# Head values in front of head 0's transposes and of head 2's scores, head 4's rows in front of head 1's scores, head 0 normalised between head 2's sine products

## The chip, the cores and the metric

The kernel runs as one program on the 8 cores of one Trainium2 chip. Each core has a tensor engine (PE), VectorE (DVE), ScalarE (ACT), GpSimd (POOL) and SyncE (SP), which issues most loads. Every engine works through its own list of instructions in order, and waits on semaphores that other engines raise. The metric is the time of the slowest core in microseconds (us), lower is better.

## The reference

A decoder block over `x` (4 x 256 x 128) with a context of 4 x 512 x 128, each part followed by a layer norm without weights:

```python
x = _layernorm(x + _L0_attn_ref(x, wq, wk, wv, wo))          # 8 heads of 128, rotary, causal
x = _layernorm(x + _L0_xattn_ref(x, ctx_1024, cos, sin, ...)) # 16 heads of 64, 512 keys, scores clipped
x = _layernorm(x + _L0_ffn_ref(x, ...))                       # causal attention, 16 heads of 8, then 8 experts, top 2
```

The first of them is the one that matters here:

```python
q = rope(einsum('bim,mhd->bhid', x, wq)); k = rope(einsum('bim,mhd->bhid', x, wk))
v = einsum('bim,mhd->bhid', x, wv)
s = einsum('bhid,bhjd->bhij', q, k) / 128, masked where i < j
p = softmax(s);  o = einsum('bhij,bhjd->bhid', p, v);  return einsum('bhid,hdm->bim', o, wo)
```

## The kernel before

A pair of cores shares one batch entry, and each core computes 128 of its 256 tokens; in the attention stage it holds queries and keys of all 256 in two token tiles. All is fp32, with the products of the cross attention's keys and values made of three passes over high and low parts.

**The attention stage.** For each head u of 8: `head_rows` (L483) multiplies the head's weights with the tokens, which gives rows of queries and keys in a bank of PSUM. DVE makes the rotary products from them: a cosine product over all 128 partitions (L999), and two sine products (L1004), each of 64 partitions, which read the other half. POOL adds the two (L1225, semaphore `a_sum`). `head_scores` (L463, L464) multiplies queries and keys. DVE masks and takes the maximum (L988), ACT the exponential (L833), DVE the reciprocal of the sum (L1013) and the division (L1018, semaphore `a_prob`). PE transposes the probabilities (L507), ACT copies them (L848), and PE multiplies them with the head's values (L517), adding all heads in one bank.

Wv and Wo are combined for each head ahead of time: `value_output_weights` (L451) makes the product of four heads, ACT copies it to `wvo` (L812), `head_values(g, t)` (L472) multiplies token tile t with it, and ACT copies the result (L816). All three use one bank, so each waits for the copy of the one before.

**Between the heads** PE works on the cross attention's keys and values: `kv_tile` (L110 to L112) needs the context's high and low parts and those of a quarter of the weights. The high part is a cast on ACT (`high_xw`, L794), the low part a subtraction on POOL (L1234), and a result is copied by ACT (`kv_out`, L802, L804) or rotated by DVE. POOL also does the rotary work of key groups 0 and 1.

**The order is written out by hand.** Each engine has a loop over steps k, with the heads' parts shifted against each other: at step k PE does the scores of head k-1, the transposes of head k-3 and the values product of head k-4, and tables such as `ROWS`, `KV_MID` and `KV_END` say at which step other pieces come. There is no scheduler behind it. On PE the rows of heads 0 to 3 stand before the loop, those of head 4 at the end of step 2, those of 5, 6 and 7 at the head of steps 4, 5 and 6.

Behind the last head comes a layer norm, whose power (-1/2) is POOL's (L269), followed on POOL by six sums that finish the rotated keys (L1203, L1205); the scores of the cross attention (L576) need the keys of their group.

**Loads.** SP issues them in a fixed order; the weights of heads 4 and 5, which `head_rows(4)` waits for (`in_aw3`), come with the ninth load, the second one of L373, behind 512 KB of value and output weights and 256 KB of the cross attention's.

Of the kernel before, what the change touches and what calls it, by code (L numbers as in the profile page):

```python
# [26 lines left out]
ALU = mybir.AluOpType  # L27
# [4 lines left out]
P = 128  # L32
D = 128
B, S = 4, 256
# [41 lines left out]
def wait(eng, sem, n):  # L76

    if n > 0:
        eng.wait_ge(sem, n)
# [13 lines left out]
def build(nc, ctx, a, out):  # L93
# [268 lines left out]
    with nc.Block() as block:  # L362
# [52 lines left out]
        def _(pe):  # L415
# [51 lines left out]
            def head_values(g, t):  # L467

                pe.wait_ge(a_wv, g + 1)
                wait(pe, a_vsb, 2 * g + t)  # L470
                ts = slice(t * P, (t + 1) * P)
                pe.matmul(bank(WV), xT[:, ts], wvo[:], start=True, stop=True).then_inc(a_V, 1)  # L472
# [23 lines left out]
            for k in range(1, AH + 4):  # L496
                if k == 1:
                    head_scores(0)
                    value_output_weights(0)
                if k in ROWS:  # L500
                    head_rows(ROWS[k])
                u = k - 3
                if 0 <= u < AH:
                    pe.wait_ge(a_prob, 2 * u + 2)
                    wait(pe, a_pT, u)
                    for j in range(3):
                        last = pe.transpose(PS[:, PT, j * P:(j + 1) * P],  # L507
                                            prob[:, u % 2, j * P:(j + 1) * P], ident)
                    last.then_inc(a_PT, 1)
                u = k - 4  # L510
                if 0 <= u < AH:
                    pe.wait_ge(a_pT, u + 1)
                    pe.wait_ge(a_rot, 3)
                    pe.wait_ge(a_vsb, 2 * (u // 4) + 2)
                    hs = slice(u * D, (u + 1) * D)
                    for j, (i, t) in enumerate(((0, 0), (0, 1), (1, 1))):
                        last = pe.matmul(PS[:, YB, i * D:(i + 1) * D], pT[:, u % 2, j * P:(j + 1) * P],  # L517
                                         v_sb[:, t, hs], start=(u == 0 and j == 0),
                                         stop=(u == AH - 1 and j > 0), skip_group_check=True)
                    last.then_inc(a_PV, 1)  # L520
                if k in (3, 6, 7):
                    head_values(k // 6, k % 6 % 3)
                if k in KV_MID:
                    kv_tile(KV_MID[k])
                u = k - 1
                if 1 <= u < AH:
                    head_scores(u)
                if k == 2:
                    head_rows(4)
                if k == 3:  # L530
                    head_values(0, 1)
                if k == 4:
                    value_output_weights(1)
                if k in KV_END:
                    kv_tile(KV_END[k])
# [246 lines left out]
        def _(act):  # L782
# [53 lines left out]
                       .then_inc(a_exp, 1)  # L836

            head_exp(0)
            high_xw(0)
            for k in range(2, AH + 3):  # L840
                u = k - 2
                if 1 <= u < AH:
                    head_exp(u)
                u = k - 3
                if 0 <= u < AH:
                    act.wait_ge(a_PT, u + 1)
                    wait(act, a_PV, u - 1)
                    act.copy(pT[:, u % 2, :], PS[:, PT, 0:3 * P]).then_inc(a_pT, 1)  # L848
                if k == 4:
                    wvo_copy(1)  # L850
                if k in (3, 6, 7):
                    value_copy(k // 6, k % 6 % 3)
                if k == 2:
                    wvo_copy(0)
                if k in KV_MID:
                    kv_out(KV_MID[k])
                if k == 3:
                    value_copy(0, 1)
                if k in KV_END:
                    kv_out(KV_END[k])  # L860
                if xw_step(k) is not None:
                    high_xw(xw_step(k))
# [99 lines left out]
        def _(dve):  # L962
# [15 lines left out]
            ln_stats(dve, ln_c, ctx_tok)  # L978
            dve.wait_ge(ln_c.stats, CT)
            dve.tensor_scalar(c_mean[:], ln_c.mv[:, :, 0], -1.0, None, ALU.mult).then_inc(c_neg, 1)  # L980
            for k in range(AH + 3):
                u = k - 2
                if 0 <= u < AH:
                    dve.wait_ge(a_S, u + 1)
                    s = bank(SB + u % 2)
                    dve.wait_ge(in_const, 16)
                    for i, w in enumerate((S, P)):
                        last = dve.tensor_tensor_reduce(s[:, S * i:S * i + w], s[:, S * i:S * i + w],  # L988
                                                        const[:, C_MASK:C_MASK + w], -1.0, FAR, ALU.add, ALU.min,
                                                        nmax[:, u % 2, i:i + 1])  # L990
                    last.then_inc(a_max, 1)
                u = k
                if u < AH:
                    dve.wait_ge(a_qk, u + 1)
                    dve.wait_ge(in_cos, 16)
                    wait(dve, a_S, u - 1)
                    raw = bank(ROWS_BANK[u])
                    both = "p (w n) -> p w n"
                    dve.tensor_tensor(rot[:, u % 2, 0, :].rearrange(both, w=2), raw.rearrange(both, w=2),  # L999
                                      a_rope[:, 0, :].unsqueeze(1).to_broadcast([P, 2, S]), ALU.mult)  # L1000
                    dve.wait_ge(in_sin, 16)
                    for r in range(2):
                        to, fr = slice(64 * r, 64 * r + 64), slice(64 - 64 * r, 128 - 64 * r)
                        last = dve.tensor_tensor(rot[to, u % 2, 1, :].rearrange(both, w=2),  # L1004
                                                 raw[fr, :].rearrange(both, w=2),
                                                 a_rope[fr, 1, :].unsqueeze(1).to_broadcast([64, 2, S]), ALU.mult)
                    last.then_inc(a_rot, 1)
                if k == AH + 1:
                    key_products(2, 0)
                u = k - 2  # L1010
                if 0 <= u < AH:
                    dve.wait_ge(a_exp, 2 * u + 2)
                    dve.reciprocal(rden[:, u % 2, :], den[:, u % 2, :]).then_inc(a_rden, 1)  # L1013
                    dve.wait_ge(a_rden, u + 1)
                    wait(dve, a_PT, u - 1)
                    for i in range(2):
                        cols = slice(S * i, S + P * i)
                        dve.tensor_scalar(prob[:, u % 2, cols], PS[:, SB + u % 2, cols], rden[:, u % 2, i:i + 1],  # L1018
                                          None, ALU.mult).then_inc(a_prob, 1)
                if k == AH + 2:  # L1020
                    key_products(2, 1)

# [373 lines left out]
```

## Time and profile before

| | |
|---|---|
| median of 3 runs (137.08 to 152.33) | 137.12 us |
| the profiled execution | 137.19 us |
| its span, core 1, the slowest | 135.4 us |
| spans of the eight cores | 134.3 to 135.4 us |
| mean granted clock of TensorE, core 1 and the others | 0.993 and 0.997 to 1.000 |
| busy share of the span: PE, DVE, ACT, POOL | 93%, 65%, 52%, 59% |
| the attention stage on core 1: PE busy from 17 to 44 us | 26.97 of 27 us |

A span runs from the first to the last instruction of a core. The busy share is a mean over stages with different limits, so for a change in one stage the rows of that stage are read: what each engine waited for, and which wait ended last.

### The profile page before, as it was taken

What the parts mean: (1) busy time and instruction counts of PE and PEld (TensorE: products, weight loads), DVE (VectorE), ACT (ScalarE), POOL (GpSimd) and SP (SyncE); (2) the same over time, 40 slices, a digit from 0 to 9 for tenths busy, and PEclk for the clock granted to TensorE, in tenths of its full rate; (3) what the DMA queues carried; (4) which work ended last, traced back from release to release, by engine and by line L of the source; (5) the groups of instructions that cost most, each with busy time, mean ns of one, the idle gap of its engine ahead of it and who ended that gap; (6) DMA issues with size and microseconds to landing.
All of it is one profiled execution on the core that took longest, in us unless ns stands there. A gap on an engine that the chain in (4) does not pass through costs nothing.

```text
span 135.4 us, 3088 instructions; the slowest of 8 cores (134.3 to 135.4 us)
## 1 busy us (share of the span) xinstructions
PE 125.4 (93%) x1152; PEld 89.8 (66%) x1152; DVE 88.5 (65%) x229; ACT 69.9 (52%) x173; POOL 79.4 (59%) x86
## 2 busy tenths in 40 slices
PE   6999699999999998999999999989889999999980
PEld 2377468997788667567757756645655665699970
DVE  0349999989797746427868867664289872376331
ACT  3042768674873628553452550500398975377640
POOL 3305955999999798899699699934303421020001
PEclk9999999999999999999999999999999999999997
DMA  4999999920000699950000000000000000000000
GB/s 111 170 240 293 304 281 333 293 79 0 2 2 5 192 236 300 315 207 0 5 0 5 0 5 0 0 5 0 0 2 0 0 5 0 0 7 0 0 0 19
DMA packets 5342, 11.56 MB, mean 85 GB/s; under 512 B 848, under 2 KB 2256, under 8 KB 5328
## 3 DMA queue, kind: packets, MB, share of 16 engines
q1 hardware_dynamic: 4896, 10.85, 27.2%
q10 hardware_dynamic: 432, 0.52, 1.7%
q8 instruction: 9, 0.15, 0.5%
q14 instruction: 5, 0.04, 0.1%
HBM read 11.31 MB, written 0.07 MB: 84 GB/s over the span
## 4 chain that ended last, share of the span: by engine, by line
PE 62%; DVE 13%; issue 12%; POOL 8%; ACT 3%; POOLq 0%; DVEq 0%; ACTq 0%
PE PS L576 7%; PE PS L117 7%; PE PS L619 7%; PE PS L483 5%; PE PS L517 4%; DVE xrd L1045 4%; PE PS L691 4%; PE PS L632 3%; POOL kT L1205 3%; POOL kT L1203 3%; PE PS L472 3%; PE PS L463 2%; PE PS L507 2%; ACT f_hi L911 2%; PE PS L702 2%
## 5 line engine op out<-in xcount | busy, mean ns | idle before, releaser
L890 ACT ACTIVATE arena_x<-PS 128x1024 f32<-128x1024 f32 x16 | 15.5, 1023 | 16.7 <-PE PS L576 16.7
L1041 DVE TENSOR_SCALAR arena_x<-arena_x 128x1024 f32<-128x1024 f32 x16 | 15.3, 977 | 10.6 <-ACT arena_x L890 10.6
L117 PE MATMUL PS<-idle 128*128 128x512 bf16 x51 | 15.9, 448 | 1.3 <-POOL idle L1208 1.3
L576 PE MATMUL PS<-qS,kT 32*128 32x256 f32 x256 | 16.1, 387 | 0.7 <-POOL kT L1205 0.3
L619 PE MATMUL PS<-arena_x,xv 128*32 128x256 f32 x256 | 15.4, 381 | 0.4 <-DVE arena_x L1041 0.4
L576 PEld LDWEIGHTS PS<-qS,kT 32*128 32x128 f32 x256 | 12.6, 184 | 4.2 <-issue 3.1
L1225 POOL TENSOR_TENSOR arena_a<-arena_a 128x512 f32<-128x512 f32 x8 | 10.2, 1280 | 6.7 <-DVE arena_a L1004 6.7
L619 PEld LDWEIGHTS PS<-arena_x,xv 128*32 128x32 f32 x256 | 8.0, 110 | 6.6 <-DVE arena_x L1041 1.2
L958 ACT ACTIVATE k_t<-PS,arena_a 128x128 f32<-128x128 f32 x32 | 9.1, 368 | 5.2 <-PE PS L763 5.2
L1258 POOL TENSOR_TENSOR xs_b<-arena_x 128x512 f32<-128x512 f32 x6 | 9.7, 1629 | 3.5 <-DVE arena_x L1041 3.5
L1258 POOL TENSOR_TENSOR xs<-arena_x 128x512 f32<-128x512 f32 x8 | 11.3, 1434 | 0.6 <-DVE arena_x L1041 0.6
L1004 DVE TENSOR_TENSOR arena_a<-PS,arena_a 64x512 f32<-64x512 f32 x16 | 11.0, 688 | 0.2
L117 PEld LDWEIGHTS PS<-idle 128*128 128x128 bf16 x51 | 5.7, 113 | 7.8 <-issue 3.9
L1045 DVE RECIPROCAL xrd<-PS 128x256 f32<-128x256 f32 x4 | 7.0, 1758 | 4.3 <-PE PS L591 1.8
L763 PE MATMUL PS<-nT,arena_a 128*128 128x128 f32 x64 | 8.6, 278 | 0.0
L1289 POOL TENSOR_TENSOR frc<-fden,minus 128x4 f32<-128x4 f32 x3 | 3.0, 1010 | 9.1 <-ACT arena_x L920 9.1
L776 PE MATMUL PS<-arena_a,k_t 128*128 128x128 f32 x64 | 8.3, 275 | 0.0
L483 PE MATMUL PS<-xT,arena_a 128*128 128x256 f32 x32 | 8.1, 381 | 0.1
L244 POOL TENSOR_TENSOR lno_r<-lno_mv,half 128x1 f32<-128x1 f32 x1 | 0.5, 548 | 12.9 <-DVE lno_mv L234 12.9
L763 PEld LDWEIGHTS PS<-nT,arena_a 128*128 128x128 f32 x64 | 7.8, 192 | 0.4 <-ACT nT L952 0.4
L920 ACT ACTIVATE arena_x<-PS,fmx 128x256 f32<-128x256 f32 x16 | 7.5, 487 | 0.5 <-DVE fmx L1090 0.4
L776 PEld LDWEIGHTS PS<-arena_a,k_t 128*128 128x128 f32 x64 | 7.7, 192 | 0.0
(174 smaller groups left out, 286.3 us busy)
## 6 DMA issues: line engine op xcount, KB each, us to landing
arena_a<-in_experts SPq DMA_DIRECT2D x8, 514.0 KB, 9.7
arena_a<-in_pack SPq DMA_DIRECT2D x2, 512.0 KB, 9.5
arena_x<-in_pack SPq DMA_DIRECT2D x4, 256.0 KB, 11.2
arena_a<-in_pack SPq DMA_DIRECT2D x3, 256.0 KB, 9.2
xwq<-in_pack SPq DMA_DIRECT2D x1, 512.0 KB, 11.9
x_wo<-in_pack SPq DMA_DIRECT2D x1, 512.0 KB, 12.7
f_wqk<-in_pack SPq DMA_DIRECT2D x1, 512.0 KB, 13.0
fc_b<-in_fc_b SPq DMA_DIRECT2D x1, 512.0 KB, 13.5
```

The source lines that it names most:

```text
L117: pe.matmul(o, idle[:, 0:P], idle[:], start=True, stop=True)
L483: last = pe.matmul(PS[:, ROWS_BANK[u], j * S:(j + 1) * S], aw[:, ws], xT[:], start=True, stop=True)
L576: last = pe.matmul(PS[:, SB + i, c * S:(c + 1) * S], kT[r, n, part, ks], qS[r, n % 2, part * S:(part + 1) * S], start=(part == 0), stop=(p ...
L619: last = pe.matmul(PS[32 * i:32 * i + 32, out_bank(n), part * S:(part + 1) * S], xv[:, 2 * j + c, 4 * n + i, part, :], xp[:, s % 2, i, c, ...
L763: last = pe.matmul(PS[:, HB + k % 2, f * P:(f + 1) * P], experts[:, k, W1 + f * P:W1 + (f + 1) * P], nT[:], start=True, stop=True)
L776: last = pe.matmul(PS[:, EB[e % 3], 0:D], hT[:, e % 2, f, :], experts[:, e, W2 + f * D:W2 + (f + 1) * D], start=(f == 0), stop=(f == FT - 1))
L890: act.activation(xp[:, s % 2, 2 * m:2 * m + 2, :, :].rearrange("p i c n -> p (i c n)"), PS[:, SB + 2 * m:SB + 2 * m + 2, :].rearrange("p a ...
L1004: last = dve.tensor_tensor(rot[to, u % 2, 1, :].rearrange(both, w=2), raw[fr, :].rearrange(both, w=2), a_rope[fr, 1, :].unsqueeze(1).to_br ...
L1041: dve.tensor_scalar(p, p, CLIP_LO, CLIP_HI, ALU.max, ALU.min).then_inc(x_clip, 1)
L1045: dve.reciprocal(xrd[:], PS[:, QB, 0:S]).then_inc(x_rd, 1)
L1225: pool.tensor_tensor(rot[:, k % 2, 0, :], rot[:, k % 2, 0, :], rot[:, k % 2, 1, :], ALU.add)\
L1258: pool.tensor_tensor(to, xp[:, s % 2, hs, 0, :], xp[:, s % 2, hs, 1, :], ALU.add).then_inc(x_s2, 1)
```

## The change

Four moves, on PE, ACT and DVE; no instruction is new or gone.

- On PE, `head_values(0, 0)` comes before head 0's transposes instead of behind them, and `head_values(0, 1)` before head 2's scores instead of behind them.
- On PE, `head_rows(4)` comes before head 1's scores instead of behind them.
- On ACT, the copies `wvo_copy(0)` and `value_copy(0, 0)` come ahead of head 1's exponentials, the first of them also ahead of the cast of the first quarter of the key weights.
- On DVE, head 0's normalisation comes between the two sine products of head 2.

Tensor engine, from head 0's scores to the first key tile, before:

```order
L463 MATMUL PS<-arena_a 128x256
L464 MATMUL PS<-arena_a 128x128
L451 MATMUL PS<-arena_a 128x128 x4
L463 MATMUL PS<-arena_a 128x256
L464 MATMUL PS<-arena_a 128x128
L483 MATMUL PS<-xT,arena_a 128x256 x2
L507 MATMUL PS<-const,arena_a 128x128 x3
L472 MATMUL PS<-wvo,xT 128x512
L110 MATMUL PS<-cT_hi,xw_hi 128x512
L111 MATMUL PS<-cT_lo,xw_hi 128x512
L112 MATMUL PS<-cT_hi,xw_lo 128x512
```

and of the change, up to head 2's scores (L463, L464 scores; L483 rows; L472 values; L507, now L509, transposes; L110 to L112 the key tile):

```order
L451 MATMUL PS<-arena_a 128x128 x4
L483 MATMUL PS<-xT,arena_a 128x256 x2
L463 MATMUL PS<-arena_a 128x256
L464 MATMUL PS<-arena_a 128x128
L472 MATMUL PS<-wvo,xT 128x512
L509 MATMUL PS<-const,arena_a 128x128 x3
L110 MATMUL PS<-cT_hi,xw_hi 128x512
L111 MATMUL PS<-cT_lo,xw_hi 128x512
L112 MATMUL PS<-cT_hi,xw_lo 128x512
L472 MATMUL PS<-wvo,xT 128x512
L463 MATMUL PS<-arena_a 128x256
L464 MATMUL PS<-arena_a 128x128
```

The rows of head 4 now stand ahead of head 1's scores, the first values ahead of the transposes, and the second values ahead of head 2's scores, which in the kernel before follow the key tile directly.

VectorE, at the products of head 2, before (L999 cosine, L1004 sine, L1013 and L1018 normalisation of head 0, L988 maximum of head 1):

```order
L999 TENSOR_TENSOR arena_a<-PS,arena_a 128x512
L1004 TENSOR_TENSOR arena_a<-PS,arena_a 64x512 x2
L1013 RECIPROCAL rden<-den 128x2
L1018 TENSOR_SCALAR arena_a<-PS,rden 128x256
L1018 TENSOR_SCALAR arena_a<-PS,rden 128x128
L988 ISA PS,nmax<-PS,const 128x256
```

and of the change (the same lines, now L1012, L1019, L986, L991, L1001):

```order
L1012 TENSOR_TENSOR arena_a<-PS,arena_a 128x512
L1019 TENSOR_TENSOR arena_a<-PS,arena_a 64x512
L986 RECIPROCAL rden<-den 128x2
L991 TENSOR_SCALAR arena_a<-PS,rden 128x256
L991 TENSOR_SCALAR arena_a<-PS,rden 128x128
L1019 TENSOR_TENSOR arena_a<-PS,arena_a 64x512
L1001 ISA PS,nmax<-PS,const 128x256
```

One of the two sine products moved behind the normalisation.

ScalarE, from head 0's exponentials to the first two key copies, before (L833 exponentials, L794 cast of key weights, L812 copy of combined weights, L848 copy of transposed probabilities, L816 copy of values, L802 copy of a key tile):

```order
L833 ACTIVATE PS,den<-PS,nmax 128x128
L794 CAST xw_hi<-arena_x 128x512
L812 COPY wvo<-PS 128x512
L833 ACTIVATE PS,den<-PS,nmax 128x256
L833 ACTIVATE PS,den<-PS,nmax 128x128
L848 COPY arena_a<-PS 128x384
L816 COPY v_sb<-PS 128x512
L802 COPY kT<-PS 128x512
L816 COPY v_sb<-PS 128x512
L802 COPY kT<-PS 128x512
```

and of the change (L835, L796, L814, L852, L818, L804):

```order
L835 ACTIVATE PS,den<-PS,nmax 128x128
L814 COPY wvo<-PS 128x512
L796 CAST xw_hi<-arena_x 128x512
L818 COPY v_sb<-PS 128x512
L835 ACTIVATE PS,den<-PS,nmax 128x256
L835 ACTIVATE PS,den<-PS,nmax 128x128
L852 COPY arena_a<-PS 128x384
L804 COPY kT<-PS 128x512
L818 COPY v_sb<-PS 128x512
L804 COPY kT<-PS 128x512
```

The cast and the first copy changed places, and the first values' copy moved ahead of head 1's exponentials.

```diff
--- before.py
+++ after.py
@@ -499,6 +499,8 @@
                     value_output_weights(0)
                 if k in ROWS:
                     head_rows(ROWS[k])
+                if k == 3:
+                    head_values(0, 0)
                 u = k - 3
                 if 0 <= u < AH:
                     pe.wait_ge(a_prob, 2 * u + 2)
@@ -518,17 +520,17 @@
                                          v_sb[:, t, hs], start=(u == 0 and j == 0),
                                          stop=(u == AH - 1 and j > 0), skip_group_check=True)
                     last.then_inc(a_PV, 1)
-                if k in (3, 6, 7):
-                    head_values(k // 6, k % 6 % 3)
+                if k in (6, 7):
+                    head_values(1, k - 6)
                 if k in KV_MID:
                     kv_tile(KV_MID[k])
-                u = k - 1
-                if 1 <= u < AH:
-                    head_scores(u)
                 if k == 2:
                     head_rows(4)
                 if k == 3:
                     head_values(0, 1)
+                u = k - 1
+                if 1 <= u < AH:
+                    head_scores(u)
                 if k == 4:
                     value_output_weights(1)
                 if k in KV_END:
@@ -836,7 +838,9 @@
                        .then_inc(a_exp, 1)
 
             head_exp(0)
+            wvo_copy(0)
             high_xw(0)
+            value_copy(0, 0)
             for k in range(2, AH + 3):
                 u = k - 2
                 if 1 <= u < AH:
@@ -848,10 +852,8 @@
                     act.copy(pT[:, u % 2, :], PS[:, PT, 0:3 * P]).then_inc(a_pT, 1)
                 if k == 4:
                     wvo_copy(1)
-                if k in (3, 6, 7):
-                    value_copy(k // 6, k % 6 % 3)
-                if k == 2:
-                    wvo_copy(0)
+                if k in (6, 7):
+                    value_copy(1, k - 6)
                 if k in KV_MID:
                     kv_out(KV_MID[k])
                 if k == 3:
@@ -978,6 +980,17 @@
             ln_stats(dve, ln_c, ctx_tok)
             dve.wait_ge(ln_c.stats, CT)
             dve.tensor_scalar(c_mean[:], ln_c.mv[:, :, 0], -1.0, None, ALU.mult).then_inc(c_neg, 1)
+
+            def head_probs(u):
+                dve.wait_ge(a_exp, 2 * u + 2)
+                dve.reciprocal(rden[:, u % 2, :], den[:, u % 2, :]).then_inc(a_rden, 1)
+                dve.wait_ge(a_rden, u + 1)
+                wait(dve, a_PT, u - 1)
+                for i in range(2):
+                    cols = slice(S * i, S + P * i)
+                    dve.tensor_scalar(prob[:, u % 2, cols], PS[:, SB + u % 2, cols], rden[:, u % 2, i:i + 1],
+                                      None, ALU.mult).then_inc(a_prob, 1)
+
             for k in range(AH + 3):
                 u = k - 2
                 if 0 <= u < AH:
@@ -1000,6 +1013,8 @@
                                       a_rope[:, 0, :].unsqueeze(1).to_broadcast([P, 2, S]), ALU.mult)
                     dve.wait_ge(in_sin, 16)
                     for r in range(2):
+                        if (k, r) == (2, 1):
+                            head_probs(0)
                         to, fr = slice(64 * r, 64 * r + 64), slice(64 - 64 * r, 128 - 64 * r)
                         last = dve.tensor_tensor(rot[to, u % 2, 1, :].rearrange(both, w=2),
                                                  raw[fr, :].rearrange(both, w=2),
@@ -1007,16 +1022,8 @@
                     last.then_inc(a_rot, 1)
                 if k == AH + 1:
                     key_products(2, 0)
-                u = k - 2
-                if 0 <= u < AH:
-                    dve.wait_ge(a_exp, 2 * u + 2)
-                    dve.reciprocal(rden[:, u % 2, :], den[:, u % 2, :]).then_inc(a_rden, 1)
-                    dve.wait_ge(a_rden, u + 1)
-                    wait(dve, a_PT, u - 1)
-                    for i in range(2):
-                        cols = slice(S * i, S + P * i)
-                        dve.tensor_scalar(prob[:, u % 2, cols], PS[:, SB + u % 2, cols], rden[:, u % 2, i:i + 1],
-                                          None, ALU.mult).then_inc(a_prob, 1)
+                if 1 <= k - 2 < AH:
+                    head_probs(k - 2)
                 if k == AH + 2:
                     key_products(2, 1)
```

## Rows read from the trace of the kernel before

**Rows 1.** Timeline of PE, core 1: start us, duration us, engine, line [idle before, releaser]
```profile
14.40 0.70 PE L463 MATMUL PS<-arena_a 128*128 128x256 f32 x2 [0.30 <-POOL arena_a L1225]
...
17.03 0.55 PE L507 MATMUL PS<-const,arena_a 128*128 128x128 f32 x3 [0.84 <-DVE arena_a L1018]
...
41.30 0.54 PE L507 MATMUL PS<-const,arena_a 128*128 128x128 f32 x3
...
52.95 2.01 PE L576 MATMUL PS<-qS,kT 32*128 32x256 f32 x32 [0.34 <-POOL kT L1205]
```

**Rows 2.** Chain that ended last, 17 to 22.5 us: start us, us on it, what
```profile
17.57 0.86 PE PS L472 x2
18.44 0.23 PE PS L110
...
19.13 0.43 PE PS L463 x2
19.56 0.22 PE PS L464 x2
19.78 0.88 PE PS L472 x2
...
21.35 0.86 PE PS L483 x4
22.21 0.33 PE PS L507 x3
```

**Rows 3.** Timeline of DVE, core 1
```profile
14.61 1.39 DVE L1004 TENSOR_TENSOR arena_a<-PS,arena_a 64x512 f32<-64x512 f32 x2
16.03 0.17 DVE L1013 RECIPROCAL rden<-den 128x2 f32<-128x2 f32 x1
16.23 0.74 DVE L1018 TENSOR_SCALAR arena_a<-PS,rden 128x256 f32<-128x256 f32 x2
16.89 0.42 DVE L988 CUSTOM_DVE_ANT_0 PS<-PS,const 128x256 f32<-128x256 f32 x1
...
19.60 0.17 DVE L1013 RECIPROCAL rden<-den 128x2 f32<-128x2 f32 x1
...
23.34 0.17 DVE L1013 RECIPROCAL rden<-den 128x2 f32<-128x2 f32 x1 [0.21 <-ACT PS L833]
...
27.45 0.17 DVE L1013 RECIPROCAL rden<-den 128x2 f32<-128x2 f32 x1 [0.57 <-ACT PS L833]
...
34.80 0.17 DVE L1013 RECIPROCAL rden<-den 128x2 f32<-128x2 f32 x1
...
37.42 0.17 DVE L1013 RECIPROCAL rden<-den 128x2 f32<-128x2 f32 x1 [1.04 <-ACT PS L833]
```

**Rows 4.** Timeline of ACT, core 1
```profile
14.89 0.61 ACT L794 CAST xw_hi<-arena_x 128x512 fp32r<-128x512 f32 x1
15.40 0.59 ACT L812 COPY wvo<-PS 128x512 f32<-128x512 f32 x1
...
19.30 0.61 ACT L802 COPY kT<-PS 128x512 f32<-128x512 f32 x1
```

**Rows 5.** Timeline of POOL, core 1
```profile
15.58 1.27 POOL L1234 TENSOR_TENSOR xw_lo<-arena_x,xw_hi 128x512 fp32r<-128x512 f32 x1
16.81 1.28 POOL L1225 TENSOR_TENSOR arena_a<-arena_a 128x512 f32<-128x512 f32 x1
...
44.78 0.71 POOL L269 TENSOR_TENSOR ln_r<-ln_v,half 128x2 f32<-128x2 f32 x1 [0.82 <-DVE ln_v L264]
```

**Rows 6.** The load of head 4's weights, core 1, then core 6: issue, landing
```profile
L373 SPq DMA_DIRECT2D arena_a<-in_pack x1: 735/735/735, 4.5 to 4.5; - x1
...
DMA to landing us min/median/max: 9.2/9.2/9.2
L373 SPq DMA_DIRECT2D arena_a<-in_pack x1: 739/739/739, 4.7 to 4.7; - x1
...
DMA to landing us min/median/max: 9.5/9.5/9.5
```

## The prediction

> **What bounds the kernel now.** The profiled execution took 137.19 us, of which the span of core 1, the slowest, is 135.4 us; the other 1.8 us lie around it and stay. The median of the three runs shown is 137.12 us, so the sum below can be read against either. The change touches only the first attention stage, from 12 to about 43 us, so I read that stretch: first the timeline of the tensor engine (PE), then the chain of waits, then the other engines' timelines.
>
> PE has two gaps there [rows 1]. It is idle for 0.30 us up to 14.40, when the scores of head 1 wait for GpSimd's rotary sum, and for 0.84 us up to 17.03, when the transposes of head 0 wait for the normalised probabilities. After 17.03 its rows have no idle time up to the last transposes at 41.30. The chain of waits agrees: from 17.03 it runs along PE alone. The chain's rows [rows 2] give what each piece costs when PE is full: values of one token tile 0.86 (0.88 the second time), a key tile 3 x 0.23 = 0.69, scores 0.43 + 0.22 = 0.65, a head's rows 0.86. The three transposes took 0.55 from a standing start [rows 1], against 0.33 inside a full stretch: a start after a wait costs about 0.2.
>
> VectorE (DVE) is nearly as full [rows 3]. From the reciprocal at 16.03 to that at 19.60 it works 3.57 us for a head without a gap; that is its floor. The later reciprocals come at 23.34, 27.45 (head 3) and 34.80 (head 5, two heads on): 3.74, 4.11 and 7.35. Above the floor that is 0.17 + 0.54 + 0.21 = 0.92 us, in which DVE waited for ScalarE's exponentials, and ScalarE stood behind copies of what PE delivers.
>
> After the stage a layer norm follows, and on GpSimd (POOL) its power and six key sums, before the second scores of the cross attention start at 52.95 [rows 1]. POOL waited 0.82 us for the variance ahead of that power at 44.78 [rows 5]. So POOL was free at 43.96, and a stage that ends up to 0.82 us sooner moves all that follows by as much, even if POOL itself gains nothing.
>
> **The change, part by part.** No instruction is added or taken away, on any engine or queue. The sum is one of order.
>
> Head 0's normalisation moves ahead of head 2's second sine product. The first product starts at 14.61 and the pair takes 1.39, so the reciprocal can start at 15.32 instead of 16.03. The exponentials of head 0 are ready by then, since ScalarE starts its next work at 14.89 [rows 4]. The last probabilities come at 16.27 instead of 16.97: 0.70 sooner. The product displaced ends at 16.97 instead of 16.00; the sum on POOL that waits for it started only at 16.81 [rows 5].
>
> Head 4's rows go ahead of head 1's scores. They fill the 0.30 us gap: PE was done at 14.10, the rows take it to 14.96 and the scores to 15.61. Head 1's scores are 0.3 us later, but DVE asks for them only at 16.89 [rows 3]. The rows need their weights, the third piece of the head weights: issued at 4.5 and landed 9.2 us later, at 13.7, on core 1; on core 6 at 4.7 + 9.5 = 14.2 [rows 6]. Core 1, which sets the time, is not held; the other cores, whose spans are shorter, may be.
>
> Head 0's first values go ahead of its transposes. They need the combined weights from ScalarE, whose copy now comes before the cast of the key weights: it starts at 14.89 and ends near 15.5 [rows 4]. PE arrives at 15.6, so there is no wait. The values last to 16.5, the transposes, ready since 16.3, to 16.8.
>
> Then comes the new wait. The cast moved back by one copy, from 14.89 to 15.40, and ends at 16.01 instead of 15.50. POOL's subtraction, which started at 15.58, was free to start at 15.55 and now waits for the cast until 16.05; at 1.27 us it ends at 17.32 [rows 5]. The first key tile needs it, so PE stands still from 16.8 to about 17.4 and pays the 0.2 for a standing start. The key tile ends at 17.4 + 0.2 + 0.69 = 18.3, the second values (0.88) at 19.2, head 2's scores (0.65) at 19.8. The second key tile waits for ScalarE's copy of the first: it started at 19.30 behind a values copy of about half a microsecond that is now made earlier [rows 4], so it ends before 19.6 and costs nothing. That tile ends at 20.5, and head 5's rows start there instead of at 21.35 [rows 2]. **PE gains 0.85 us.** Head 2's scores need POOL's sum for head 2, now from 17.32 to 18.6: in time by a few tenths.
>
> Moving the second values ahead of head 2's scores brings a copy forward and moves no sum.
>
> Does the rest of the stage keep the 0.85? The exponentials of heads 2, 3 and 5 stood behind PE's deliveries, so they come up to 0.85 sooner and DVE's 0.92 us go. But DVE pays a little: now its 0.74 us of probabilities, begun at 16.23, overlap the maximum's start at 16.89 by 0.08 us, while a half-height product starts only when the operation before is over [rows 3]. With the product between, that overlap is lost: between nothing and 0.1 us, and I take 0.1, since each product in these rows behaves so. DVE can thus come 0.82 us sooner, which is less than PE's 0.85 and binds at the end.
>
> The Trainium skill has a rule that says so too ("VectorE: DVE Perf Modes", section "Two Vector instructions with no wait between them"): an instruction whose operands start in another quadrant than those before is held until all earlier Vector work is finished. By the rule the interleaving adds a hold; without it DVE would gain 0.92 and PE's 0.85 would bind, and the sum would be 0.05 us better.
>
> **Sum:** the stage ends 0.8 us sooner, POOL's 0.82 us of waiting passes it on, and every later piece depends on its own engines. 137.19 - 0.8 = 136.4 us.
>
> **The rivals.**
> *All gaps go.* If the key tile does not wait, because the cast or POOL is quicker than I have it, PE gains up to 0.6 + 0.2 more. But DVE's 0.92 and POOL's waiting cap what passes at about 0.9, and head 6's reciprocal, which waited 1.04 us [rows 3], can add a tenth or two beyond that. 136.0 us. Against it: the cast is plainly one copy later.
> *Late weights.* From the landing of head 4's weights to the start of head 5's rows PE needs a standing start, the rows, scores, values, transposes, key tile, values, scores and key tile: 0.2 + 0.86 + 0.65 + 0.86 + 0.33 + 0.69 + 0.88 + 0.65 + 0.69 = 5.8 us. A landing up to 20.5 - 5.8 = 14.7 us hides behind the wait for the key tile. If on the slowest core they land at 15.1, half of the gain is left: 136.8 us. For it: the landings read differ by 0.5 us. Against: both lie before 14.7.
> *DVE alone sets the pace.* DVE did nothing sooner up to 23.34, since its 3.57 us for each head are the same in any order. If its waits for the exponentials stay for another reason than PE's deliveries, PE only meets new waits at its transposes. Then 137.1 us, no change. For it: before 23.34 DVE has no gap at all. Against: the gaps of 0.21 and 0.57 end with exponentials that ScalarE does behind copies from PE.
> *Slower.* The mechanism is head 4's rows at the head of PE's queue, with head 1's scores and all else behind them, waiting for their weights. By the same 5.8 us, a landing after 21.35 - 5.8 = 15.5 us makes the change a loss, us for us; before, nothing was held by it. A landing at 16.3 gives 137.19 + 0.8 = 138.0 us. Against it: the two landings read are 13.7 and 14.2.
> The Trainium skill ("DMA: Bandwidth & Descriptors", section "Queues, rings and completion order") says that a load's semaphore is raised only after every earlier write of that DMA engine, so these rows depend on all loads queued before theirs. No run here shows such a late landing.
>
> **How the numbers follow.** Forecast (136.2 to 136.7): 0.58. All gaps go: 0.12. Late weights: 0.10. DVE alone: 0.13. Slower: 0.05; other things 0.02. The range takes in the first four and leaves out most of the last: 135.7 to 137.2. The changes of either sign are small: a difference of 2%, 2.7 us, is about what a measurement can tell here from no change. No case but the last, and that only with a landing near 18 us, comes near it: faster by over 2% 0.02, slower by over 2% 0.03, within 0.95.
>
> **What would show it.** In the profile after: no idle time of PE before head 1's scores; the transposes of head 0 near 16.5 and free of a wait for DVE; a wait of about half a microsecond before the first key tile, put down to POOL; head 5's rows near 20.5; DVE's reciprocal of head 5 near 34.0; the last transposes near 40.5; POOL's power near 44.0. I would be wrong if PE waits for a load at head 4's rows on the slowest core, if DVE waits as long as before for the exponentials of heads 2, 3 and 5, or if the scores at 52.95 do not move with the power.

## The result and the profile after

The changed kernel takes **136.53 us** (median of 5 runs, 136.29 to 136.6) against 137.12; the ratio is **0.9952, 95% interval 0.9937 to 0.9967**, and by the ratio it gained 0.66 us, give or take 0.2 (the two medians differ by 0.59). The forecast was 136.4. Its profiled execution took 136.34 us with a span of 134.6 us on core 4, the slowest, against 137.19 and 135.4. In some executions, of the kernel before as well, cores show a mean granted clock near 0.82 and take 150 us or more, and on one chip all cores showed some 0.93; ratios are of executions without cores near 0.82, and in a profile that has such cores I read the others.

The cores do not begin the stage together. Times inside the stage are therefore taken below from one mark that both kernels have: the start on PE of the first product of the combined weights (L451). It lies at 12.00 to 13.04 on the cores before (13.04 on core 1) and at 12.19 to 12.84 now (12.84 on core 4). Counted from there, in us:

| | transposes of head 0 | first key tile | head 5's rows | head 5's reciprocal (DVE) | last transposes |
|---|---|---|---|---|---|
| before, eight cores | 3.98 to 3.99 | 4.83 to 4.84 | 8.15 to 8.17 | 21.76 to 21.79 | 28.26 to 28.29 |
| changed, core 4 | 3.93 | 4.45 | 7.43 | 21.04 | 27.55 |
| changed, the other seven | 3.59 to 4.21 | 4.27 to 4.46 | 7.39 to 7.43, core 6 7.59 | 21.00 to 21.20 | 27.51 to 27.55, core 6 27.69 |

On core 0 of the changed kernel the mark itself came 0.29 us late: L451 started 0.51 after the last scores of head 0 (L464), 0.22 on the other cores, and its load landed at 12.4. The times counted from it are that much too small, so core 0 and core 6 are the two whose head 5's rows are late, by about a quarter and 0.16 us.

The stage ends 0.73 us sooner, and all of it is won before head 5's rows: from these to the last transposes both kernels take 20.1 us. The chain of waits, which counts each piece once, has the first key tile end at 19.13 - 13.04 = 6.09 before [rows 2] and at 18.22 - 12.84 = 5.38 now:

```profile
17.29 0.47 PE PS L110
17.76 0.24 PE PS L111
17.99 0.23 PE PS L112
18.22 0.86 PE PS L472 x2
```

So 0.71 us of it is won by then.

The timeline of PE of the changed kernel, core 4 (columns as in [rows 1], where the lines of before stand; L483 is a head's rows, L509 the transposes, L110 the start of a key tile):

```profile
12.84 1.06 PE L451 MATMUL PS<-arena_a 128*128 128x128 f32 x8
14.31 1.10 PE L483 MATMUL PS<-xT,arena_a 128*128 128x256 f32 x4 [0.42 <-issue]
...
16.77 0.49 PE L509 MATMUL PS<-const,arena_a 128*128 128x128 f32 x3
17.29 0.47 PE L110 MATMUL PS<-cT_hi,xw_hi 128*128 128x512 f32 x1
...
20.27 1.02 PE L483 MATMUL PS<-xT,arena_a 128*128 128x256 f32 x4
...
40.39 0.54 PE L509 MATMUL PS<-const,arena_a 128*128 128x128 f32 x3
...
52.05 2.01 PE L578 MATMUL PS<-qS,kT 32*128 32x256 f32 x32 [0.34 <-POOL kT L1212]
```

The gaps of 0.30 and 0.84 us are gone. A new one of 0.42 us stands before head 4's rows. The profile puts it down to "issue", as it shows no engine that ended it. A load did: the view of head 4's weights on core 4 shows them issued at 4.5 and landed 9.7 us later, at 14.2, 0.1 before the rows start:

```profile
L373 SPq DMA_DIRECT2D arena_a<-in_pack x1: 707/707/707, 4.5 to 4.5; - x1
...
DMA to landing us min/median/max: 9.7/9.7/9.7
```

The timeline of POOL, core 4, which answers to [rows 5]:

```profile
15.87 1.28 POOL L1241 TENSOR_TENSOR xw_lo<-arena_x,xw_hi 128x512 fp32r<-128x512 f32 x1 [0.49 <-ACT xw_hi L796]
...
43.86 0.71 POOL L269 TENSOR_TENSOR ln_r<-ln_v,half 128x2 f32<-128x2 f32 x1 [0.58 <-DVE ln_v L264]
```

and of ACT, against [rows 4]:

```profile
14.69 0.58 ACT L814 COPY wvo<-PS 128x512 f32<-128x512 f32 x1
15.15 0.63 ACT L796 CAST xw_hi<-arena_x 128x512 fp32r<-128x512 f32 x1
```

The cast now comes after the copy, POOL waits 0.49 us for it and ends at 17.15, and PE's first key tile starts at 17.29. POOL still waits for the layer norm's variance, 0.58 us instead of 0.82, so it passes on what the stage won: its power comes 31.02 us after the mark instead of 31.74, and the second scores of the cross attention, at 52.05, come 39.21 after it instead of 39.91. The timeline of DVE, core 4, against [rows 3]:

```profile
15.11 0.17 DVE L986 RECIPROCAL rden<-den 128x2 f32<-128x2 f32 x1
15.31 0.74 DVE L991 TENSOR_SCALAR arena_a<-PS,rden 128x256 f32<-128x256 f32 x2
16.09 0.69 DVE L1019 TENSOR_TENSOR arena_a<-PS,arena_a 64x512 f32<-64x512 f32 x1
16.70 0.41 DVE L1001 CUSTOM_DVE_ANT_0 PS<-PS,const 128x256 f32<-128x256 f32 x1
17.13 0.08 DVE L1001 DVE_READ_ACCUMULATOR2_ANT nmax<- 128x1 f32 x1
...
33.88 0.17 DVE L986 RECIPROCAL rden<-den 128x2 f32<-128x2 f32 x1
36.50 0.17 DVE L986 RECIPROCAL rden<-den 128x2 f32<-128x2 f32 x1 [1.03 <-ACT PS L835]
```

Its waits of 0.21 and 0.57 us for heads 2 and 3 are gone. Head 5's is not: its reciprocal comes 3.71 us after head 4's, 0.14 above the 3.57 of a head without a gap, where before it was 0.21.

### The profile page after: what moved, and what is told of

Read it like the earlier page. It is cut to its first block, busy times and chain, and to the rows that moved or that the text cites. A ratio compares the mean times of both kernels' runs of the same rounds, so it can differ in the third digit from the quotient of the medians.

```text
span 134.6 us, 3084 instructions; the slowest of 8 cores (133.8 to 134.6 us)
## 1 busy us (share of the span) xinstructions
PE 124.4 (92%) x1148; PEld 90.0 (67%) x1152; DVE 88.5 (66%) x229; ACT 69.8 (52%) x173; POOL 79.5 (59%) x86
## 4 chain that ended last, share of the span: by engine, by line
PE 60%; DVE 14%; issue 12%; POOL 8%; ACT 3%; POOLq 0%; DVEq 0%; ACTq 0%
PE PS L578 7%; PE PS L621 7%; PE PS L117 6%; PE PS L483 5%; PE PS L519 4%; DVE xrd L1052 4%; PE PS L634 3%; POOL kT L1210 3%; POOL kT L1212 3%; PE PS L463 3%; PE PS L472 3%; PE PS L509 2%; ACT arena_x L922 2%; DVE f_st L1089 2%; PE PS L110 2%
## 5 line engine op out<-in xcount | busy, mean ns | idle before, releaser
L892 ACT ACTIVATE arena_x<-PS 128x1024 f32<-128x1024 f32 x16 | 15.5, 1022 | 16.7 <-PE PS L578 16.7
L117 PE MATMUL PS<-idle 128*128 128x512 bf16 x47 | 14.5, 449 | 1.4 <-POOL idle L1215 1.3
L1019 DVE TENSOR_TENSOR arena_a<-PS,arena_a 64x512 f32<-64x512 f32 x16 | 11.0, 688 | 0.2
L483 PE MATMUL PS<-xT,arena_a 128*128 128x256 f32 x32 | 8.2, 384 | 0.5 <-issue 0.4
```

The source lines that it names most:

```text
L117: pe.matmul(o, idle[:, 0:P], idle[:], start=True, stop=True)
L483: last = pe.matmul(PS[:, ROWS_BANK[u], j * S:(j + 1) * S], aw[:, ws], xT[:], start=True, stop=True)
L892: act.activation(xp[:, s % 2, 2 * m:2 * m + 2, :, :].rearrange("p i c n -> p (i c n)"), PS[:, SB + 2 * m:SB + 2 * m + 2, :].rearrange("p a ...
```

## The experiments

Two theories on how the moves work together: they **overlap**, each only moving PE to the next of several waits, or they **add up**, each worth the gap it closes. Two on what bounds the stage once PE is let run: PE itself, or DVE with its 3.57 us a head.

**Only the interleaving on DVE.** The kernel before with

```diff
                     for r in range(2):
+                        if (k, r) == (2, 1):
+                            head_probs(0)
```

> The kernel before with one part of the change: head 0's normalisation between head 2's sine products. On PE, from the start of the combined weights' products (L451) to the start of head 5's rows, the kernel before takes 8.15 us on every core, the changed one 7.43 (7.39 and 7.59 on two); from there to the last transposes both take 20.1. Theory A (the copies must move too): the transposes come 0.7 us sooner, but the second values wait for ScalarE's copy of the first, which still stands behind head 1's exponentials and those behind VectorE's maximum, about where it was; head 5's rows at 8.0 to 8.15 us, the time within 0.2 us of before. Theory B (the parts add up, and this one is worth its 0.7 us on its own): 7.4 to 7.5 us, and the time 0.6 to 0.7 us under before.

Ratio 1.001 (1.0 to 1.0019): no gain. Head 5's rows come at 8.22 to 8.24 on seven cores, 0.07 later than before and a little beyond theory A's 8.15. Core 4 has 7.97, but its mark came late: head 0's reciprocal stands at 2.02 there and at 2.27 on the others, and the rest is shifted alike. The timeline of PE, core 6:

```profile
16.32 0.55 PE L507 MATMUL PS<-const,arena_a 128*128 128x128 f32 x3
...
19.64 1.10 PE L472 MATMUL PS<-wvo,xT 128*128 128x512 f32 x2 [0.33 <-ACT v_sb L816]
...
21.28 1.02 PE L483 MATMUL PS<-xT,arena_a 128*128 128x256 f32 x4
```

and of ACT:

```profile
17.73 0.45 ACT L833 ACTIVATE PS<-PS,nmax 128x256 f32<-128x256 f32 x1 [1.73 <-DVE nmax L998]
...
18.89 0.60 ACT L816 COPY v_sb<-PS 128x512 f32<-128x512 f32 x1
```

The transposes do come 0.7 us sooner, at 16.32 instead of the 17.03 of [rows 1]; L451 starts at 13.04 on both cores. Then the second values wait for the copy of the first, which stands behind head 1's exponentials, and those wait for DVE's maximum, which the interleaving makes 0.06 later. The gap moved behind three more pieces of work: values, key tile and head 2's scores.

**The change without the interleaving.** Head 0's normalisation behind both products again.

```diff
-                        if (k, r) == (2, 1):
-                            head_probs(0)
...
-                if 1 <= k - 2 < AH:
+                if 0 <= k - 2 < AH:
```

> The changed kernel with head 0's normalisation back behind both sine products; the moves on PE and ScalarE stay. Theory A (the moves overlap: the values fill PE's gap, and the first key tile waits for POOL's low part until 17.3 in any case): head 5's rows at 7.3 to 7.45 us after the start of L451, so the gain stays or grows by up to 0.1, and VectorE does not pay the 0.06 us that its maximum of head 1 came later. Theory B (the parts add up): the transposes of head 0 come 0.7 us later and all behind them, 7.9 to 8.15 us, and the time is that of before.

Ratio 0.9963 (0.995 to 0.9976), which overlaps the change's. Three cores whose load was in time have head 5's rows at 7.41 to 7.44, as with the interleaving. Timeline of PE, core 0:

```profile
16.65 0.55 PE L509 MATMUL PS<-const,arena_a 128*128 128x128 f32 x3
17.10 0.47 PE L110 MATMUL PS<-cT_hi,xw_hi 128*128 128x512 f32 x1
```

The transposes start from a standing start, at 3.99 as before, and the first key tile follows at 4.44, in the changed kernel at 4.45. So the interleaving, which closes the larger of the two gaps, is not needed. What is needed lies in the moves on PE and ACT. The same run shows what the load can do; timeline of PE, core 6:

```profile
12.23 1.06 PE L451 MATMUL PS<-arena_a 128*128 128x128 f32 x8
14.73 1.10 PE L483 MATMUL PS<-xT,arena_a 128*128 128x256 f32 x4 [1.44 <-issue]
...
20.55 1.02 PE L483 MATMUL PS<-xT,arena_a 128*128 128x256 f32 x4
```

and the view of the load, which was issued at 5.0:

```profile
DMA to landing us min/median/max: 9.6/9.6/9.6
```

Here head 4's weights landed at 14.6, and head 5's rows come at 8.32, 0.16 later than in the kernel before.

**The early load alone.** Two loads of the change swapped.

```diff
-            xw_part(0)
             aw_part(2)
+            xw_part(0)
```

> The changed kernel with the load of head 4's weights ahead of the first quarter of the key weights, nothing else. Theory A (the first key tile waits for POOL's low part anyway): head 4's rows at 0.89 us after the start of L451 on every core, head 5's rows still at 7.43, no core late, and the time 0 to 0.15 us under the changed kernel, from the cores that were late. Theory B (the wait for the load, 0.3 to 0.6 us, is what the change lost): 7.0 us, and 0.4 us less.

For this run, the two below it and the one with DVE's second product moved no ratio can be given, as too few whole runs could be used; I read the traces. On the six cores at full clock head 4's rows start at 0.89 to 1.00 and PE's wait for them is gone, but head 5's rows are still at 7.41 to 7.43 on five, and at 7.32 on the sixth, whose mark came about 0.1 late. Timeline of PE, core 1:

```profile
13.93 1.03 PE L483 MATMUL PS<-xT,arena_a 128*128 128x256 f32 x4
...
17.48 0.47 PE L110 MATMUL PS<-cT_hi,xw_hi 128*128 128x512 f32 x1 [0.50 <-POOL xw_lo L1241]
```

The wait of half a microsecond that the prediction placed before the key tile stands there as soon as the load is early. In the changed kernel the two waits share the same time. The one whole run that can be used took 136.41 us.

**Head 4's rows back behind head 1's scores**, in the changed kernel.

```diff
-                if k == 2:
-                    head_rows(4)
                 u = k - 1
                 if 1 <= u < AH:
                     head_scores(u)
+                if k == 2:
+                    head_rows(4)
```

> The changed kernel with head 4's rows back behind head 1's scores; the other moves stay. Theory A (the wait for POOL's low part ahead of the first key tile takes whatever this move gains, so that the move is worth nothing and only exposes PE to the load): PE's 0.3 us gap before head 1's scores is back, the key tile starts where it did, 4.44 us after the start of L451, head 5's rows at 7.43 on all eight cores, none of them late, and the time is within 0.1 us of the changed kernel's. Theory B (each gap filled counts): 7.7 us, and 0.3 us more time than the changed kernel.

Timeline of PE, core 1:

```profile
13.85 0.70 PE L463 MATMUL PS<-arena_a 128*128 128x256 f32 x2 [0.29 <-POOL arena_a L1232]
...
16.94 0.48 PE L110 MATMUL PS<-cT_hi,xw_hi 128*128 128x512 f32 x1
```

The gap before head 1's scores is back on five of the six cores at full clock (0.26 to 0.30 us). On all six the key tile starts at 4.44 or 4.45 and head 5's rows are at 7.42 to 7.43; none is late. This move is worth nothing here, and it is what exposes PE to the load. The one whole run that can be used took 136.04 us. The interleaving and this move were each taken out alone, not both at once, so that the moves left, the values and the two copies of ACT, carry the gain by themselves is concluded and not measured.

**A late load.** The changed kernel with the load one place later.

```diff
-            aw_part(2)
             xw_part(1)
+            aw_part(2)
```

> The changed kernel with the load of head 4's weights one place later, behind the second quarter of the key weights (256 KB, some 0.85 us). Theory A (the slower rival of the prediction: head 4's rows stand at the head of PE's queue, and head 5's rows follow their start by 5.8 us): head 4's rows at 2.2 to 2.8 us after the start of L451, head 5's rows at 8.0 to 8.6 us, the stage's gain gone, and the time 0.7 to 1.1 us above the changed kernel, so about that of before or up to 0.4 us more. Theory B (the load is hidden by the later waits): 7.43 us and the time of the changed kernel.

Of the four cores at full clock three are late. Timeline of PE, core 4:

```profile
11.97 1.06 PE L451 MATMUL PS<-arena_a 128*128 128x128 f32 x8
14.77 1.10 PE L483 MATMUL PS<-xT,arena_a 128*128 128x256 f32 x4 [1.74 <-issue]
...
20.59 0.59 PE L483 MATMUL PS<-xT,arena_a 128*128 128x256 f32 x2
```

and the view of the load:

```profile
L373 SPq DMA_DIRECT2D arena_a<-in_pack x1: 670/670/670, 5.4 to 5.4; - x1
...
DMA to landing us min/median/max: 9.3/9.3/9.3
```

On those three head 4's rows start at 2.74 to 2.80 and head 5's rows at 8.57 to 8.62: 5.82 us lie between, as on core 6 of the run without the interleaving. The fourth core got its weights in time and has 7.44. Behind the mark the spans of the three last 122.8 us, that of the fourth 121.7, and in the kernel before 122.3 to 122.4: here late weights make a core 1.1 us slower than one in time and 0.4 slower than before, the upper end of theory A. The whole runs that can be used are three, 136.84, 138.44 and 138.48 us, 0.3 and 1.9 above the changed kernel's median; in the two slower ones a single core at a clock of 0.981 or 0.988 took 136.6 or 136.7 us. The time of this kernel is thus shown only roughly, and why those cores were that slow was not traced.

**The two waits taken away.** The early load, and the first quarter of the key weights cast and subtracted in halves.

```diff
-                act.copy(xw_hi[:, cs], xw[:, cs]).then_inc(x_whi, 1)
+                for h in range(2):
+                    cs = slice(256 * h, 256 * h + 256)
+                    act.copy(xw_hi[:, cs], xw[:, cs]).then_inc(x_whi, 1)
...
+                        hs = slice(256 * h, 256 * h + 256) if c == 0 else cs
+                        pool.tensor_tensor(xw_lo[:, hs], xw[:, hs], xw_hi[:, hs].bitcast(F32), ALU.subtract)\
+                            .then_inc(x_wlo, 1)
```

> The changed kernel without its two waits: head 4's weights are loaded ahead of the first quarter of the key weights, and that quarter is cast and subtracted in two halves, so that the first key tile waits only for the first. PE should not wait at head 4's rows (0.4 us in the changed kernel on the slowest core) nor at the first key tile. Theory A (another wait takes their place: the second key tile for ScalarE's copy of the first, behind head 1's exponentials): head 5's rows at 7.2 to 7.3 us after the start of L451, and 0.1 to 0.15 us off the time of the changed kernel. Theory B (PE's waits are all that stands there): 6.8 to 6.9 us, 0.5 us off the time.

Ratio 0.9943 (0.9924 to 0.9962). The first key tile starts at 3.69 instead of 4.45, 0.76 us sooner, and head 5's rows at 7.36 to 7.38: of the 0.76 only 0.06 is left. Timeline of PE, core 1:

```profile
16.71 0.48 PE L110 MATMUL PS<-cT_hi,xw_hi 128*128 128x512 f32 x1
...
19.62 0.47 PE L110 MATMUL PS<-cT_hi,xw_hi 128*128 128x512 f32 x1 [0.15 <-ACT kT L809]
```

Head 2's scores now wait for POOL's sum, which ends at 18.49 where they start at 18.54, and the second key tile waits for ACT's copy of the first, as theory A had it; its 7.2 to 7.3 fell short by 0.07.

**And the key copy early.** As the last kernel, with ACT's copy of the first key tile ahead of head 1's exponentials.

```diff
             value_copy(0, 0)
+            kv_out(0)
```

> As the kernel with the split cast and the early load, and ScalarE also copies the first key tile before head 1's exponentials. Head 5's rows at 6.8 to 6.95 us after the start of L451. Theory A (VectorE binds: 3.57 us a head, and in the changed kernel only 0.14 us above that up to head 5): the last transposes come only 0.1 to 0.2 us sooner than the changed kernel's 27.55, with waits for the probabilities on PE, and the time is 0.8 to 0.9 us under before. Theory B (PE binds the whole stage): 27.0 us, and the time 1.2 us under before.

Ratio **0.9933 (0.9917 to 0.9949)**, 136.18 us. Head 5's rows come at 6.97 to 7.00 on six cores, 0.45 us before the changed kernel's, but the last transposes at 27.40 to 27.44 on seven, 0.14 sooner. Timeline of PE, core 1:

```profile
30.55 0.40 PE L112 MATMUL PS<-xw_hi,cT_lo 128*128 128x512 f32 x1
30.79 0.52 PE L509 MATMUL PS<-const,arena_a 128*128 128x128 f32 x3
...
33.79 0.40 PE L112 MATMUL PS<-xw_hi,cT_lo 128*128 128x512 f32 x1
34.33 0.55 PE L509 MATMUL PS<-const,arena_a 128*128 128x128 f32 x3
...
39.84 0.55 PE L509 MATMUL PS<-const,arena_a 128*128 128x128 f32 x3
```

and of DVE:

```profile
22.62 0.17 DVE L992 RECIPROCAL rden<-den 128x2 f32<-128x2 f32 x1
26.19 0.17 DVE L992 RECIPROCAL rden<-den 128x2 f32<-128x2 f32 x1
29.76 0.17 DVE L992 RECIPROCAL rden<-den 128x2 f32<-128x2 f32 x1
33.33 0.17 DVE L992 RECIPROCAL rden<-den 128x2 f32<-128x2 f32 x1
```

DVE's reciprocals stand 3.57 us apart, the floor, up to head 5. Head 5's transposes follow its reciprocal by 1.00, and they come 3.54 us after head 4's, where PE's own work takes 3.22 in the changed kernel. There PE waits for DVE: the transposes start 0.54 after the product before them, where head 4's, in a full stretch, start 0.24 after theirs. Up to head 5 this is the bound.

**DVE's second product moved behind head 7's normalisation**, in that kernel. The third argument, new here, chooses one of the two products of a key tile: 0 the first, 1 the second.

```diff
                 if k == AH + 1:
-                    key_products(2, 0)
+                    key_products(2, 0, 0)
                 if 1 <= k - 2 < AH:
                     head_probs(k - 2)
+                if k == AH + 1:
+                    key_products(2, 0, 1)
```

> The kernel with the split cast, the early load and the early key copy, and VectorE's second product of a key tile between head 7's maximum and its reciprocal moved behind head 7's normalisation, so that one product of 0.6 us stands there instead of two. Theory A (VectorE's chain sets the end of the stage: the last transposes come 0.99 us after head 7's reciprocal in every kernel so far): the reciprocal waits now for the exponentials only, 0.15 to 0.25 us sooner, the last transposes at 27.15 to 27.25 us after the start of L451 instead of 27.40, and the time about 0.2 us less, 1.1 us under before. Theory B (PE binds there): 27.40 and no difference.

Theory A fell. Timeline of DVE and of PE, core 1:

```profile
38.63 0.17 DVE L995 RECIPROCAL rden<-den 128x2 f32<-128x2 f32 x1 [0.34 <-ACT PS L840]
...
39.80 0.49 PE L509 MATMUL PS<-const,arena_a 128*128 128x128 f32 x3
```

Head 7's reciprocal comes at 26.23 instead of 26.41, as it said, but the last transposes stay at 27.40 to 27.43. In all kernels here, at full clock, they come 5.50 to 5.54 us after head 5's transposes: from there on PE is full. DVE binds up to head 5, PE behind it; that the last transposes had followed the last reciprocal by 0.99 was a coincidence, as here it is 1.17. The two whole runs that can be used took 136.10 and 136.30 us, as without this move.

**Both kernels side by side.**

> The changed kernel, unchanged, on the same chip and beside the same runs of the kernel before as the next one. Theory A (the stage is 0.73 us shorter on a core whose load is in time, less where it is late): ratio 0.994 to 0.996. Theory B (the first measurement was luck of when the loads came): 0.998 to 1.0.

> The kernel with the split cast, the early load and the early key copy, beside the changed kernel. Theory A (VectorE's floor at head 5 leaves 0.14 us, and no core is late for head 4's weights, which costs the changed kernel another 0.1 to 0.2 us in the slowest core): 0.2 to 0.35 us under the changed kernel. Theory B (what PE gains up to head 5's rows, 0.46 us, passes on): 0.45 to 0.6 us.

The ratios are 0.9944 (0.9915 to 0.9973) for the changed kernel, as its theory A had it, and 0.9911 (0.9882 to 0.994) for the other; the medians are 145.25 us before, 144.47 and 143.76. By the ratios the two kernels are 0.5 us apart and by the medians 0.7, more than theory A's 0.2 to 0.35, nearer to theory B's 0.45 to 0.6, and more than the 0.14 us of the stage. These are the runs with a clock of some 0.93, at which PE's pieces take longer (on core 7 of the changed kernel the transposes of heads 1 and 2 lie 4.83 us apart instead of 4.11), so the balance of PE and DVE read above need not hold for them, and the intervals overlap. I take from it only that the kernel with all three additions is no slower; in both measurements it has the lower ratio.

## Why the prediction was right, and where it was not

- **Sum.** 0.8 us forecast, 0.66 in time and 0.73 in the stage. The term that was too large is PE's 0.85. From the end of POOL's subtraction to the end of the first key tile I had 0.97 us; the chain of waits has the tile end at 18.22, 1.07 after 17.15. From the wait's end to PE's start it took 0.14, and the first product added 0.47 instead of 0.23. POOL ended 0.03 later than forecast, and both together are the 0.13 between 0.85 and 0.72. Behind the stage the 0.72 of POOL's power became 0.70 at the second scores and 0.6 at the end of core 4's span (121.8 us behind the mark against 122.4); where that last tenth went was not traced.
- **Which engine binds at the end.** I had DVE's 0.82 just below PE's 0.85. It was PE's 0.73; DVE's floor lies at 20.90 for head 5's reciprocal (0.86 under before), as the kernel with the key copy early showed, and the change reached 21.04. So of DVE's 0.92 us of waits 0.14 stayed.
- **The weights of head 4.** This step failed, and one of the signs of being wrong came with it: PE does wait for the load on the slowest core. Without that wait the rows start 0.89 after the mark; here every core is held, by 0.25 to 0.87 us beyond that, the slowest by 0.58, of which the profile shows 0.42 as idle. The rival's 5.8 us from the start of these rows to head 5's came out at 5.82, but its limit of 14.7 was taken from core 1 and compared with landings of other cores, which begin the stage up to 1.0 us sooner. The limit goes with the core's own mark: 7.43 - 5.82 = 1.61 after L451. That is 14.65 on core 1 before, but only 13.84 on core 6, whose landing of 14.2 [rows 6] was past it already. In the run without the interleaving a landing at 14.6 made core 6 0.9 us late. Core 4, the slowest, had 0.14 us to spare: that the forecast came out is owed to this margin too.
- **The interleaving.** Its 0.70 us for the transposes was right and its worth nothing, alone or in the change. My working showed the reason, the key tile at 17.4 in any case, but did not draw it. Nor did leaving it out give the 0.05 us that I had worked out: the last transposes stayed at 27.53 to 27.55 on the cores whose load was in time, as PE's chain, and not DVE's, set them.
- **The lost overlap on DVE.** Forecast 0.1 us, measured 0.06: head 1's reciprocal at 6.62 instead of 6.56. The size was right by luck, as it is lost at another place. The product at 16.09 does start only after the 0.74 us begun at 15.31. But the maximum at 16.70 starts 0.08 before that product ends, as much as it overlapped the probabilities before. What is late is the reading of the maximum: now at 17.13, 0.02 after the maximum's 0.41 us, and before 0.08 ahead of the end of its 0.42:

```profile
17.23 0.14 DVE L988 DVE_READ_ACCUMULATOR2_ANT nmax<- 128x1 f32 x1
```

With the rule named in the prediction (the Trainium skill, "VectorE: DVE Perf Modes", "Two Vector instructions with no wait between them") all three rows agree. It compares outputs with outputs and inputs with inputs, each within one memory, and judges the reading of an accumulator as an instruction of its own. The product writes SBUF in another quadrant than the probabilities did and is held; the maximum writes PSUM where its predecessor there did and is not; its reading writes SBUF in another quadrant than the product and is held.

- **The rivals.** *DVE alone* fell: the waits for heads 2 and 3 went with PE's earlier deliveries. *All gaps go* had PE gain 0.6 + 0.2 us more without the wait for the key tile; with both waits taken away 0.06 was left, since POOL's sum and ACT's copy took their place. With the key copy early too, the stage ended 0.86 us sooner, near the rival's cap of 0.9. *Slower* has its mechanism seen, on core 6 of one run and with the late load, but its limit of 15.5 was again core 1's: on any core it is a start of head 4's rows 2.33 after L451 (8.15 - 5.82).
- **POOL.** It passed it on: 0.58 us of waiting left of 0.82. I had taken the 0.82 as a cap, with POOL free no sooner than before. It was free 0.48 us sooner, counted from the mark, so the cap lies higher: in the kernel with the key copy early POOL's power came 0.87 sooner, with 0.47 of waiting left.

## What to carry to other kernels

In a stretch where all engines are nearly full, closing a gap on one of them can do no more than move it to the next wait: before counting it, follow the same engine to the first wait that the change does not touch, and take the moves together, as a move that is worth 0.7 us by its gap can be worth nothing beside another. Work pulled to the front of a queue to fill a gap brings its own loads with it; the margin of the landing belongs in the sum, with its spread over cores and executions, and each core's landing is held against that core's own start of the stage. And two chains that end together look like one: only taking work off one of them tells which bounds.

## What the runs showed of the hardware

The same 256 KB load, ninth of its queue, landed 8.6 to 9.7 us after its issue over the eight cores of the changed kernel; in the run without the interleaving, head 4's rows started 1.39 us after the mark on one core and 2.50 on another.

A first product of a key tile after a wait adds 0.47 us to PE's chain, and one in a full stretch 0.23. In the timeline both last 0.47 us: in a full stretch the first half lies under the end of the product before.

On DVE, an instruction after another was seen to start up to 0.08 us before the end of the one in front (the maximum), or 0.02 to 0.04 us after it (the displaced product, the reading of the maximum).
